# Wide attention: the low halves of the weights in two VectorE pieces around the last two maxima, none on GpSimd

**Profile.** One profiled execution on the slowest core, in us unless ns is written; L12 is line 12 of the kernel. 1 busy time (PEld: TensorE's weight loads), 2 busy tenths in 40 slices (PEclk: granted clock), 3 DMA queues, 4 the chain that ended last, 5 costly groups with the idle time before them and its releaser, 6 DMA issues.

```text
span 242.1 us, 5440 instructions; the slowest of 8 cores (236.9 to 242.1 us)
## 1 busy us (share of the span) xinstructions
PE 201.0 (83%) x2254; PEld 149.7 (62%) x2254; DVE 162.9 (67%) x390; ACT 80.7 (33%) x159; POOL 71.6 (30%) x92
## 2 busy tenths in 40 slices
PE   5675986587999877769699967799999999799993
PEld 3463653455974465454578743377777788678892
DVE  8589447678686695787552555979999973352454
ACT  3045571405210242321650116565556652000000
POOL 8953326844735100010212010343333330100001
PEclk9999799959797999999985599999999999979999
DMA  4899970000000000000000000000000000000000
GB/s 110 257 268 345 326 265 5 3 0 4 3 0 3 0 1 3 0 0 3 3 0 3 0 0 4 0 3 0 3 3 0 3 4 0 3 0 0 3 0 22
DMA packets 2040, 9.96 MB, mean 41 GB/s; under 512 B 224, under 2 KB 864, under 8 KB 1760
## 3 DMA queue, kind: packets, MB, share of 16 engines
q1 hardware_dynamic: 2016, 9.61, 12.8%
HBM read 9.48 MB, written 0.13 MB: 40 GB/s over the span
## 4 chain that ended last, share of the span: by engine, by line
PE 53%; DVE 31%; ACT 7%; issue 3%; DMA 3%; POOL 1%; SPq 1%; POOLq 0%; DVEq 0%
PE PS L407 6%; PE PS L911 6%; DVE NMW L1766 4%; DVE NMP L1405 4%; DMA R<-in_rows 3%; PE PS L806 2%; PE PS L761 2%; DVE AREA L1378 2%; PE PS L926 2%; PE PS L807 2%; DVE K L1364 2%; PE PS L579 2%; PE PS L772 2%; PE PS L821 2%; PE PS L792 2%
## 5 line engine op out<-in xcount | busy, mean ns | idle before, releaser
L407 PE MATMUL PS<-identb 128*128 128x128 bf16 x394 | 32.5, 244 | 3.4 <-POOL identb L1174 2.1
L407 PEld LDWEIGHTS PS<-identb 128*128 128x128 bf16 x394 | 28.6, 112 | 6.4 <-POOL identb L1174 2.1
L1307 POOL TENSOR_TENSOR AREA<-AREA 128x1024 f16<-128x1024 f32 x8 | 16.8, 2095 | 42.9 <-ACT AREA L1125 42.9
L1125 ACT ACTIVATE AREA<-PS,LN_LIFT 128x512 f32<-128x512 f32 x32 | 20.3, 684 | 15.2 <-PE PS L792 15.2
L1187 POOL TENSOR_TENSOR SM<-SM,powm 128x1 f32<-128x1 f32 (+2 forms) x12 | 7.4, 620 | 56.8 <-DVE SM L1335 56.8
L1766 DVE TENSOR_REDUCE NMW<-PS 128x1 f16<-128x512 f32 x32 | 20.9, 698 | 3.1 <-PE PS L772 2.8
L958 ACT ACTIVATE AREA<-PS,LN_LIFT 128x512 f32<-128x512 f32 (+1 forms) x24 | 14.9, 632 | 21.7 <-PE PS L457 19.8
L1199 POOL TENSOR_TENSOR AREA<-AREA 128x512 f16<-128x512 f32 (+1 forms) x10 | 9.7, 980 | 40.8 <-ACT AREA L958 40.6
L1771 DVE TENSOR_TENSOR AREA<-AREA 128x1024 f16<-128x1024 f32 x8 | 18.9, 2368 | 0.2
L1405 DVE TENSOR_REDUCE NMP<-PS 128x4 f16<-128x512 f32 (+2 forms) x24 | 14.1, 624 | 5.6 <-PE PS L424 5.4
L806 PE MATMUL PS<-V,AREA 128*128 128x65 f16 x256 | 17.5, 192 | 0.0
(11 more groups left out here) (307 smaller groups left out, 443.6 us busy)
## 6 DMA issues: line engine op xcount, KB each, us to landing
W<-in_w SPq DMA_DIRECT2D x1, 3460.0 KB, 31.2
W<-in_w SPq DMA_DIRECT2D x1, 2400.0 KB, 20.4
AREA<-in_convrows SPq DMA_DIRECT2D x1, 768.0 KB, 12.7
AREA<-in_w SPq DMA_DIRECT2D x1, 512.0 KB, 10.1
R<-in_rows SPq DMA_DIRECT2D x1, 512.0 KB, 10.9
W<-in_w SPq DMA_DIRECT2D x1, 416.0 KB, 13.8
W<-in_w SPq DMA_DIRECT2D x1, 259.0 KB, 7.9
W<-in_w SPq DMA_DIRECT2D x1, 256.0 KB, 3.0
```

The lines of the kernel that those rows point to most:

```text
L407: mm(bank(4 + n % 2 if k is None else k, 0, P), identb[:], identb[:], start=True, stop=True)
L1125: f(PX[:, c % 2, kt, :], bank(3 + (NK * c + kt) % 2), ACT.Exp, scale=float(XD) ** -0.5, bias=LN_LIFT[:]).then_inc(*did("px"))
L1307: g_.tensor_tensor(halves(a, 1), a, halves(a, 0), ALU.subtract).then_inc(*did("xlo_pool"))
```

**Starting point.**

- median of 3 runs: 245.36 us (242.22 to 245.37)
- the profiled execution: time: 243.79 us
- its span, slowest core (4): 242.1 us; cores 236.9 to 242.1 us
- PE / PEld busy: 201.0 us (83%) / 149.7 us (62%)
- DVE / ACT / POOL busy: 162.9 us (67%) / 80.7 us (33%) / 71.6 us (30%)
- low weights, VectorE, L1771, 128x1024: x8, 18.9 us, mean 2368 ns; 1370 ns the shortest
- low weights, GpSimd, L1307, 128x1024: x8, 16.8 us, mean 2095 ns
- row maxima, L1766, 128x512: x32, 20.9 us, mean 698 ns
- chain of waits, by engine: PE 53%, DVE 31%, ACT 7%

**Reference program.**

```python
xn = layer_norm(x, ln_g, ln_b)
cn = layer_norm(context, cln_g, cln_b)
q = (xn @ Wq).reshape(b, n, HEADS, DIM_HEAD).transpose(0, 2, 1, 3) * scale
kv = cn @ Wkv                                   # one k and one v for all 16 heads
k, v = (kv[..., :DIM_HEAD], kv[..., DIM_HEAD:])
attn = jax.nn.softmax(jnp.einsum('bhid,bjd->bhij', q, k), axis=-1)
out = jnp.einsum('bhij,bjd->bhid', attn, v)
out = out.transpose(0, 2, 1, 3).reshape(b, n, INNER) @ Wo
ff = xn @ Wff1
h, gate = (ff[..., :FF_INNER], ff[..., FF_INNER:])
out = out + jax.nn.silu(gate) * h @ Wff2
```

**Change tried.** The low weights of keys 256 to 511 move from GpSimd to VectorE. VectorE makes the low weights of pair c in two pieces of 128x1024: keys 0 to 255 ahead of maxima 2 and 3 of pair c+1, keys 256 to 511 behind them. TensorE's weighing of pair c waits for both through one semaphore.

```diff
             def wide_weigh(c, head):
                 if head == 0:
-                    pe.wait_ge(sig["xlo"], c + 1)
-                    pe.wait_ge(sig["xlo_pool"], c + 1)
+                    pe.wait_ge(sig["xlo"], 2 * c + 2)
...
             inverse_root(1, 1, True)
-            for c in range(NP):
-                pool.wait_ge(sig["px"], NK * c + NK)
-                a = PX[:, c % 2].rearrange("p k n -> p (k n)")[:, 1024:2048]
-                g_.tensor_tensor(halves(a, 1), a, halves(a, 0), ALU.subtract).then_inc(*did("xlo_pool"))
             inverse_root(NT)
...
-            def wide_low_weights(c):
-                dve.wait_ge(sig["px"], NK * c + 2)
-                a = PX[:, c % 2].rearrange("p k n -> p (k n)")[:, 0:1024]
+            def wide_low_weights(c, half):
+                dve.wait_ge(sig["px"], NK * c + 2 * half + 2)
+                a = PX[:, c % 2].rearrange("p k n -> p (k n)")[:, half * 1024:half * 1024 + 1024]
                 v.tensor_tensor(halves(a, 1), a, halves(a, 0), ALU.subtract).then_inc(*did("xlo"))
...
                 else:
                     wide_ff(c + 2 - NP)
+                if c < NP:
+                    wide_low_weights(c, 0)
                 if c + 1 < NP:
                     wide_max(c + 1, 2)
                     wide_max(c + 1, 3)
                 if c < NP:
-                    wide_low_weights(c)
+                    wide_low_weights(c, 1)
```

**Estimate beforehand.** The prediction took a loop through TensorE, ScalarE and VectorE as the bound, not one engine's work. Terms of 6.85, about 1.05 and 0.1 us made 8.0 us, from 245.36 to 253.4 us; it took 253.0, range 249.5 to 256.0 us.

**After the run.** The edit cost 3.8% of the run time.

| | before | after |
|---|---|---|
| median | 245.37 us (242.22 to 245.64, 4 runs) | 254.56 us (252.42 to 257.34, 4 runs) |
| ratio after/before | | 1.038, 95% interval 1.025 to 1.050 |
| profiled execution: time / span of its slowest core | 243.79 / 242.1 us | 252.42 / 250.7 us |
| PE / DVE / POOL busy | 201.0 / 162.9 / 71.6 us | 200.5 / 166.7 / 54.9 us |

The kernel is 3.8% slower. In some executions the cores take some per cent longer at a lower granted clock, and the ratios leave these out (257.34 us here, and 254.96 us among the ten runs of the first experiment).

The account below looks back on a forecast made before the run.

Parts of the forecast that it names:

- 1.37 us put into that loop: Wide attention: the first low-weights piece stands between low query half and last two maxima, adding 1.37 us to a round.
- strongest way to another outcome: Piece fits into time VectorE and TensorE regain; loop falls to about 6.6 us, kernel about 245 us; within 2% given 0.10.
- VectorE's load stays the same: VectorE's low weights: two pieces without GpSimd cost 2.74 us, 0.08 us more than the one piece now.
- Rounds 2 to 6, 6.85 us: Iterations 2 to 6: the row follows the maxima at once, so each grows by 1.37 us, 6.85 us together.
- Round 1, put at 1.05 us: Iteration 1: 0.3 us of slack between maxima and row, so it grows by about 1.05 us.
- Round 0, 0.1 us: Iteration 0: low weights stood on the chain already, so it grows by only 0.1 us.
- From iteration 7 on I expect nothing: Iterations from 7 on: no maxima there, so no change expected.

Follow-up runs that it names:

- the first experiment: The changed kernel with both VectorE low-weights pieces moved behind maxima 2 and 3, GpSimd still making none; 243.37 us, 0.993 of the kernel before.

**Why the prediction was right, and which of its terms was too small.**

**The main cause: the place of the piece, not the work.** The change put one 1.39 us piece of low weights ahead of the last two maxima, for which TensorE waits in every round. The prediction said so: the wide attention turns in a loop (TensorE's queries, ScalarE's copy, VectorE's low query half, the last two maxima, TensorE's row and what follows it in order), and 1.37 us put into that loop is paid in each round. A round is one turn of it, numbered 0 to 8 by the iteration in which it starts. From row to row, in the middle of the stage, the round went from 6.89 to 8.31 us and the kernel from 245.37 to 254.56 us (3.8%). With the same two VectorE pieces both behind the maxima, and GpSimd still idle, the round was 6.89 us and the kernel took 243.4 us. With GpSimd kept and VectorE's single piece moved ahead of the maxima, VectorE worked least (5.24 us a round) and the kernel still took 254.3 us. With 512 columns ahead in place of 1024 a round grew by 0.79 us for a piece of 0.77 us. The prediction's strongest way to another outcome, that the piece fits into time regained and the loop falls back to TensorE's own 6.6 us, did not come: TensorE worked 6.64 us a round before and after, and the rest of the 8.31 us it waited.

**VectorE's load stays the same: right, with one row misread.** The prediction put two pieces without GpSimd at 2.74 us against 2.66 us for one beside GpSimd. They took 1.39 and 1.36 us apart, and 2.63 us back to back. Before, VectorE's piece (128x1024) started at 178.32 us while GpSimd's ran from 177.86 to 179.76 us, and took 2.66 us. The prediction read the piece of 1.37 us at 158.01 us as one that GpSimd did not overlap. GpSimd did overlap it, from 158.26 us on, and was itself the longer one, 2.83 us for 1.90:

```profile
158.26 2.83 POOL L1307 TENSOR_TENSOR AREA<-AREA 128x1024 f16<-128x1024 f32 x1 [4.72 <-ACT AREA L1125]
...
177.86 1.90 POOL L1307 TENSOR_TENSOR AREA<-AREA 128x1024 f16<-128x1024 f32 x1 [4.99 <-ACT AREA L1125]
```

The Trainium skill, page "SBUF — State Buffer", section "Who interferes with whom", says that a VectorE instruction with two inputs in SBUF and a GpSimd instruction that reads SBUF exclude each other, and the one that starts second waits for the first. The trace agrees in the order: whichever began second was the longer one. The size is a little less than a full wait, which would have made it 179.76 - 178.32 + 1.37 = 2.81 us in place of 2.66 us. The 1.37 us held as the price of a piece without GpSimd all the same.

**Rounds 2 to 6, 6.85 us: right.** They grew by 6.99 us together; the piece took 1.39 us rather than 1.37, and one more issue gap of about 0.03 us came with it. Round 1, put at 1.05 us, grew by 1.24 us. The prediction took the 0.31 us between maxima and row for slack, but 0.04 us lies there in every round; with the longer piece that gives 1.15 us, and the last 0.09 us was not traced.

**Round 0, 0.1 us: the step that failed.** It grew by 2.26 us. The prediction reasoned that the low weights were on the chain there already, behind the maxima, so that moving one piece ahead would change nothing. But TensorE waited for the row in that round too (1.44 us before), and the path through the row and the next queries was only about 0.3 us shorter than the one through the low weights (the queries began at 154.08 us and their 0.88 us, as the chain of waits counts them, and ScalarE's copy of 0.61 us would have been done at 155.6 us; VectorE came free at 155.9 us):

```profile
154.08 1.03 PE L761 MATMUL PS<-XNT,W 128*128 128x256 f32 x4
```

Moving the piece ahead made that near second path the longest: 1.22 us, as the round took 7.11 us with the clock held up, against 5.89 us before. The other 1.04 us is a thing that the prediction left out: TensorE's wait grew to 2.81 us, its granted clock then fell from the 2.4 to the 1.2 GHz level, and the matmuls behind the row came 0.43 us apart, where they come 0.22 us apart at the upper level. With 40 filling matmuls in that wait, whose result nothing reads, the clock stayed up, and the round went from 8.15 to 7.11 us. With GpSimd kept and VectorE's piece ahead, two cores of one execution kept the clock and had 7.1 us, the six others 8.05 to 8.20 us.

**"From iteration 7 on I expect nothing": small miss.** Round 8 grew by 0.36 us: the last pair's two pieces (2.66 us together) run back to back on VectorE ahead of a norm, where one piece took 1.40 us before, and TensorE's output product waits 0.5 us for that norm. With GpSimd kept and only the place changed, round 8 was 4.00 us, so this part is the second piece and not the place.

**The total came closer than its terms, by luck.** The terms made 8.0 us, that is 253.4 us, for which the prediction took 253.0 us without saying why; the stage grew by 10.8 us, and the median moved by 9.2 us. In the two profiles 1.7 us was given back in the last layer, where the clock fell on four of eight cores before and on none after, and 0.5 us by an earlier start of the stage. Neither is shown to follow from the change: with 40 filling matmuls added to the changed kernel the clock fell in the last layer of seven cores. The prediction's 253.0 us for 254.56 us owes part of its closeness to such terms, which it did not have.

**What to carry to other kernels.**

In this pipeline an operation moved on its engine cost next to nothing (behind the maxima, 0.3 us in the whole stage) or its full length (ahead of them, in rounds 2 to 6), depending on one question: does it stand between the last thing that a cross-engine loop delivers and the next thing that the loop waits for? Ask it before counting busy time; here an engine with 2.3 us free in a round still held up the loop. And look at the second-longest path as well as the chain that is shown, as it may be 0.3 us behind, and at what TensorE's clock does when a wait is made about twice as long (1.44 to 2.81 us here).

**What the runs showed of the hardware.**

- The same wait of TensorE brought the clock down on some cores and not on others. With VectorE's piece ahead and GpSimd kept, the two cores that kept the clock in round 0 (7.1 us) had waited 2.84 us for the row, and the six that lost it (8.05 to 8.20 us) 2.80 to 2.82 us. In the changed kernel a core lost it after 2.84 us too. With a quarter ahead the wait was 2.21 us on every core; one core kept the clock (6.47 us) and seven lost it (7.7 to 7.8 us). The two cores that kept their clock show that the length of the wait alone doesn't decide. The Trainium skill, page "TensorE: Matmul & The Clock Gate", section "HAM oscillation — how this bites in real kernels", describes matmul bursts that begin cold after each wait. The filled wait agrees with it: there no core fell in round 0.
- The float32-minus-bfloat16 subtraction into interleaved float16 took 0.77 us for 512 columns, 1.37 us for 1024 and 1.97 us for 1536: about 0.6 us per 512 columns (0.60 / 512 = 1.17 ns a column) and 0.17 us left over, an estimate from these three lengths.
- The last layer takes 33.4 to 33.5 us on some cores and 34.7 to 35.2 us on others, with the same instructions. On every core of the longer kind the granted clock read 0.66 to 0.75 in the second 5 us of the layer, on every other core 1.00. One such stretch weighs as much as a fifth of this change. With VectorE's piece ahead and GpSimd kept, the two cores with the long last layer were the two that had kept the clock in round 0. With a quarter ahead seven cores lost it in round 0 and seven in the last layer, so no rule comes out of it.
